# Eight-head attention taken by pairs of heads instead of head by head

**Trace summary.** One profiled execution on the slowest core, in us unless ns is written; L12 is line 12 of the kernel. 1 busy time (PEld: TensorE's weight loads), 2 busy tenths in 40 slices (PEclk: granted clock), 3 DMA queues, 4 the chain that ended last, 5 costly groups with the idle time before them and its releaser, 6 DMA issues.

```text
span 1118.0 us, 24799 instructions
## 1 busy us (share of the span) xinstructions
PE 982.9 (88%) x10183; PEld 652.8 (58%) x10215; DVE 653.7 (58%) x1607; ACT 405.5 (36%) x790; POOL 77.6 (7%) x167
## 2 busy tenths in 40 slices
PE   3879799999999896789888797999999989868995
PEld 2655546666667374448557373566666664652764
DVE  4796846655654436653659685566556542658145
ACT  3632235444453204034345222444445512220531
POOL 2120200000000010000212101000000000100001
PEclk9986999999999999769899699999999999985989
DMA  8000000000000000000010000000000000000000
GB/s 205 4 4 2 0 1 1 1 1 2 1 1 1 1 1 0 1 3 4 1 46 5 1 1 0 1 1 1 2 1 1 2 1 1 1 1 1 4 2 20
DMA packets 14572, 9.12 MB, mean 8 GB/s; under 512 B 5817, under 2 KB 13782, under 8 KB 14454
## 3 DMA queue, kind: packets, MB, share of 16 engines
q1 hardware_dynamic: 14006, 7.40, 2.6%
q10 hardware_dynamic: 256, 0.05, 0.0%
q0 software_dynamic: 192, 0.01, 0.0%
HBM read 6.41 MB, written 1.05 MB: 7 GB/s over the span
## 4 chain that ended last, share of the span: by engine, by line
PE 74%; DVE 16%; ACT 4%; issue 4%; DMA 1%; POOL 1%; SPq 0%; DVEq 0%; POOLq 0%; ACTq 0%
PE PS L519 61%; PE PS L706 5%; PE PS L734 3%; PE PS L732 2%; DVE mx L1580 2%; PE PS L605 2%; DVE bn L1341 1%; ACT arena_q L1211 1%; DVE mx L1398 1%; DVE arena_w L1403 1%; DVE x_tm L1351 1%; POOL rstd L452 1%; DVE arena_q L1414 1%; ACT arena_w L1115 1%; DVE arena_q L1419 1%
## 5 line engine op out<-in xcount | busy, mean ns | idle before, releaser
L519 PE MATMUL PS<-arena_q 128*32 128x64 f32 (+6 forms) x3136 | 320.7, 367 | 19.4 <-ACT arena_q L1053 5.5
L519 PEld LDWEIGHTS PS<-arena_q 128*32 128x32 f32 (+3 forms) x3136 | 162.2, 152 | 149.4 <-issue 103.2
L1053 ACT ACTIVATE arena_w<-PS 128x384 f32<-128x384 f32 (+1 forms) x180 | 95.0, 528 | 193.8 <-PE PS L734 175.8
L1467 DVE TENSOR_REDUCE mx<-PS 128x1 f32<-128x666 f32 x128 | 108.9, 851 | 78.0 <-PE PS L519 75.9
L519 PE MATMUL PS<-arena_w,arena_q 128*64 128x128 f32 (+3 forms) x3200 | 143.2, 264 | 4.6 <-issue 2.5
L519 PEld LDWEIGHTS PS<-arena_w,arena_q 128*64 128x64 f32 (+3 forms) x3200 | 120.4, 125 | 15.1 <-issue 14.5
L1475 DVE COPY arena_w<-PS 128x384 f32<-128x384 f32 x128 | 71.1, 555 | 75.1 <-PE PS L706 75.1
L1151 ACT ACTIVATE arena_w<-PS,nb 128x666 f32<-128x666 f32 x128 | 104.6, 817 | 23.5 <-DVE nb L1468 16.8
L1053 ACT ACTIVATE arena_q<-PS 128x512 f32<-128x512 f32 (+6 forms) x60 | 40.8, 709 | 140.1 <-PE PS L519 133.2
L450 POOL TENSOR_TENSOR veps<-mv,epsilon 128x4 f32<-128x4 f32 x36 | 7.2, 199 | 876.0 <-DVE mv L1345 848.7
L706 PE MATMUL PS<-table,arena_w 128*128 128x128 f32 x384 | 66.4, 282 | 1.4 <-ACT arena_w L1151 1.4
(11 more groups left out here) (252 smaller groups left out, 1397.4 us busy)
## 6 DMA issues: line engine op xcount, KB each, us to landing
x_tm<-in_x SPq DMA_DIRECT2D x4, 256.0 KB, 6.0
c_w<-in_L_ffn_weights SPq DMA_DIRECT2D x2, 512.0 KB, 6.7
out_x<-result SPq DMA_DIRECT2D x4, 256.0 KB, 2.9
table<-in_table SPq DMA_DIRECT2D x1, 834.0 KB, 4.6
arena_w<-in_table SPq DMA_DIRECT2D x1, 576.0 KB, 7.3
b_wkv<-in_L_xattn_Wkv SPq DMA_DIRECT2D x1, 512.0 KB, 7.0
c_tm<-in_ctx SPq DMA_DIRECT2D x4, 77.0 KB
arena_w<-in_L_ffn_W_fc SPq DMA_DIRECT2D x1, 256.0 KB, 5.2
```

The lines of the kernel that those rows point to most:

```text
L519: return pe.matmul(out_, lhsT, rhs, start=start, stop=stop, skip_group_check=True)
L1053: return act.activation(dst, src, ACT.Copy)
L1467: own(s, dve.tensor_reduce(mx[s][:, u:u + 1], PS[s][:, 0:NK], AX, ALU.max))
```

**Timings so far.**

| what | value |
|---|---|
| time, median of 3 | 1121.0 us (1120.38 to 1121.75) |
| the profiled execution's own time | 1119.79 us |
| its span in the trace | 1118.0 us |
| TensorE matmuls busy | 982.9 us, 88% of the span |
| VectorE busy | 653.7 us, 58% |
| ScalarE busy | 405.5 us, 36% |
| granted TensorE clock, mean | 0.93 |
| stretch 200 to 250 us, inside the changed stage: TensorE, VectorE, ScalarE busy | 50.00, 28.50, 24.68 us, clock 1.00 |

**Reference program.**

```python
# latents: x, 512 tokens; context: 154 tokens; h = 8 heads, d = 64
q = (ln @ Wq) * d ** -0.5          # ln, xn: layer norms of the latents and the context
k = concat([rope(xn @ Wk), ln @ Wk])   # 666 keys
v = concat([xn @ Wv, ln @ Wv])
attn = softmax(einsum('bhid,bhjd->bhij', q, k))
out = einsum('bhij,bhjd->bhid', attn, v) @ Wo
x = layernorm(x + out)
```

**Patch.** A unit is now a pair of heads on a query tile, 16 a stream. The scores of both heads lie one behind the other in banks 0 to 2 (1332 columns), and their four products alternate between the row halves. VectorE takes both maxima in one instruction. The twelve transposes go in three rounds of four through bank 3, of which ScalarE copies out two and VectorE one. The value products go into the first 128 columns of bank 2 once the exponentials of the stream's next unit are done, and VectorE copies them out unnormalised. Once a head pair (four tiles) the sums are inverted, spread by four products into bank 3 and multiplied in by one instruction over 512 columns. The two streams are offset by half a unit, and the blocks of one stream are interleaved with those of the other.

```diff
-XU = XH * NT
+XG = XH // 2
+XU = XG * NT
...
-        xPT = [view(a, 0, 4, 6, P) for a in arena_w]
+        xPT = [view(a, 0, 12, P) for a in arena_w]
+        xspread = [view(a, 1536, NT, P) for a in arena_w]
         rot = [view(a, 0, 4, SC) for a in arena_w]
-        xr = [v[:].rearrange("p a b -> p (a b)")[:, 0:P] for v in y]
...
-                def x_turn_a(u, s):
-                    pe.wait_ge(x_exp[s].sem, x_exp[s].at(turn, u + 1))
+                def x_rows(u, s):
+                    hp, t = u // NT, u % NT
                     if u:
-                        pe.wait_ge(x_eb[s].sem, x_eb[s].at(turn, u))
-                    for c in range(3):
-                        m = pe.transpose(bank(s, 2)[:, c * P:(c + 1) * P], xp[s][:, u % 2, c * P:(c + 1) * P], ident)
-                    m.then_inc(x_ta[s].sem, 1)
-                def x_scores(u, s):
-                    hp, t, h = u // 8, u // 2 % 4, u % 2
-                    if u == 0:
+                        pe.wait_ge(x_exp[s].sem, x_exp[s].at(turn, 2 * u))
+                        if u >= 2:
+                            pe.wait_ge(x_po[s].sem, x_po[s].at(turn, u - 1))
+                    else:
                         pe.wait_ge(x_cv[s].sem, x_cv[s].at(turn, 3))
                         pe.wait_ge(x_ca[s].sem, x_ca[s].at(turn, 3))
-                    elif u % 2 == 0 and u >= 4:
-                        pe.wait_ge(x_rc[s].sem, x_rc[s].at(turn, u // 2 - 1))
-                    if u < XU:
+                    def part(h, a, b):
                         r = slice(64 * h, 64 * h + 64)
-                        q = xq[s][r, hp, t * P:(t + 1) * P]
-                        mm(bank(s, 0), q, xk[s][r, hp, 0:S])
-                        m = mm(bank(s, 1)[:, 0:SC], q, xk[s][r, hp, S:NK])
-                    if u % 2 and u >= 3:
-                        pe.wait_ge(x_rs[s].sem, x_rs[s].at(turn, (u - 1) // 2))
-                        m = mm(bank(s, 1)[:, 256:384], spread[s][:], ident)
-                    m.then_inc(x_sc[s].sem, 1)
-                def x_turn_b(u, s):
-                    pe.wait_ge(x_ea[s].sem, x_ea[s].at(turn, u + 1))
-                    p = xp[s][:, u % 2, :]
-                    pe.transpose(bank(s, 2)[:, 0:P], p[:, 3 * P:S], ident)
-                    for c in range(2):
-                        m = pe.transpose(bank(s, 2)[0:CH, (c + 1) * P:(c + 2) * P], p[:, S + c * CH:S + (c + 1) * CH], ident)
-                    m.then_inc(x_tb[s].sem, 1)
-                def x_values(j, s):
-                    hp, t = j // 4, j % 4
-                    pe.wait_ge(x_ea[s].sem, x_ea[s].at(turn, 2 * j + 2))
-                    pe.wait_ge(x_eb[s].sem, x_eb[s].at(turn, 2 * j + 2))
-                    if j:
-                        pe.wait_ge(x_no[s].sem, x_no[s].at(turn, j))
-                    for c in range(6):
+                        return mm(PS[s][:, h * NK + a:h * NK + b], xq[s][r, hp, t * P:(t + 1) * P], xk[s][r, hp, a:b])
+                    part(0, S, NK).then_inc(x_r0[s].sem, 1)
+                    part(1, 2 * BANK - NK, NK)
+                    part(0, 0, S)
+                    pe.wait_ge(x_r0[s].sem, x_r0[s].at(turn, u + 1))
+                    part(1, 0, 2 * BANK - NK).then_inc(x_rw[s].sem, 1)
+                def x_turn(u, r, s):
+                    if r < 2:
+                        pe.wait_ge(x_exp[s].sem, x_exp[s].at(turn, 2 * u + 1 + r))
+                    if r:
+                        pe.wait_ge(x_ea[s].sem, x_ea[s].at(turn, 2 * u + r))
+                    elif u:
+                        pe.wait_ge(x_eb[s].sem, x_eb[s].at(turn, u))
+                        if u % NT == 1 and u > NT:
+                            pe.wait_ge(x_no[s].sem, x_no[s].at(turn, u // NT))
+                    for j in range(4):
+                        h, c = (4 * r + j) // 6, (4 * r + j) % 6
+                        at, n = (c * P, P) if c < 4 else (S + (c - 4) * CH, CH)
+                        m = pe.transpose(bank(s, 3)[0:n, j * P:(j + 1) * P], xp[s][:, h, at:at + n], ident)
+                    m.then_inc(x_tn[s].sem, 1)
+                def x_values(u, part, s):
+                    hp = u // NT
+                    if part == 0:
+                        pe.wait_ge(x_exp[s].sem, x_exp[s].at(turn, min(2 * u + 4, 2 * XU)))
+                        pe.wait_ge(x_ea[s].sem, x_ea[s].at(turn, 2 * u + 2))
+                        pe.wait_ge(x_eb[s].sem, x_eb[s].at(turn, u + 1))
+                    for c in range(3 * part, 3 * part + 3):
                         k = P if c < 4 else CH
                         for h in range(2):
                             col = (2 * hp + h) * 64
-                            m = mm(bank(s, 3)[64 * h:64 * h + 64, t * P:(t + 1) * P], xv[s][0:k, c, col:col + 64],
-                                   xPT[s][0:k, (2 * j + h) % 4, c, :], start=c == 0, stop=c == 5)
-                    m.then_inc(x_pv[s].sem, 1)
+                            m = mm(bank(s, 2)[64 * h:64 * h + 64, 0:P], xv[s][0:k, c, col:col + 64],
+                                   xPT[s][0:k, 6 * h + c, :], start=c == 0, stop=c == 5)
+                    if part:
+                        m.then_inc(x_pv[s].sem, 1)
+                def x_spread(hp, s):
+                    pe.wait_ge(x_iv[s].sem, x_iv[s].at(turn, hp + 1))
+                    pe.wait_ge(x_eb[s].sem, x_eb[s].at(turn, min(NT * hp + NT + 1, XU)))
+                    for t in range(NT):
+                        m = mm(bank(s, 3)[:, t * P:(t + 1) * P], xspread[s][:, t, :], ident)
+                    m.then_inc(x_sp[s].sem, 1)
...
-                for u in range(XU + 2):
-                    for s in both:
-                        if 1 <= u <= XU:
-                            x_turn_a(u - 1, s)
-                        if u != XU:
-                            x_scores(u, s)
-                        if 1 <= u <= XU:
-                            x_turn_b(u - 1, s)
-                        if u >= 3 and u % 2:
-                            x_values((u - 3) // 2, s)
+                x_products(1, 0)
+                x_products(1, 1)
+                x_products(2, 0)
+                x_products(3, 0)
+                x_products(2, 1)
+                x_rows(0, 0)
+                x_products(3, 1)
+                for k in range(2 * XU + 3):
+                    u, s, v, o = k // 2, k % 2, (k - 1) // 2, (k - 1) % 2
+                    if k and u < XU:
+                        x_rows(u, s)
+                    if v % NT == 1 and v > NT:
+                        x_spread(v // NT - 1, o)
+                    if k == 2 * XU + 2:
+                        x_spread(XG - 1, s)
+                    if 1 <= v <= XU:
+                        x_values(v - 1, 0, o)
+                    if 1 <= u <= XU:
+                        x_turn(u - 1, 1, s)
+                    if 1 <= v <= XU:
+                        x_values(v - 1, 1, o)
+                    if 1 <= u <= XU:
+                        x_turn(u - 1, 2, s)
+                    if 0 <= v < XU:
+                        x_turn(v, 0, o)
+                x_spread(XG - 1, 1)
...
-                def x_exp_unit(u, s):
+                def x_exp_head(u, h, s):
                     act.wait_ge(x_nb[s].sem, x_nb[s].at(turn, u + 1))
-                    if u >= 2:
-                        act.wait_ge(x_tb[s].sem, x_tb[s].at(turn, u - 1))
-                    act.activation(xp[s][:, u % 2, :], PS[s][:, 0:NK], ACT.Exp, scale=XD ** -0.5, bias=nb[s][:, u:u + 1],
-                                   accum_out=sums[s][:, u:u + 1]).then_inc(x_exp[s].sem, 1)
-                def x_copy_b(u, s):
-                    act.wait_ge(x_tb[s].sem, x_tb[s].at(turn, u + 1))
-                    if u >= 4:
-                        act.wait_ge(x_pv[s].sem, x_pv[s].at(turn, (u - 4) // 2 + 1))
-                    copy(xPT[s][:, u % 4, 3:6, :].rearrange("p c q -> p (c q)"),
-                         bank(s, 2)[:, 0:3 * P]).then_inc(x_eb[s].sem, 1)
-                def x_copy_rsum(j, s):
-                    if j == XU // 2 - 1:
-                        act.wait_ge(x_sc[s].sem, x_sc[s].at(turn, XU + 1))
-                    if j:
-                        act.wait_ge(x_no[s].sem, x_no[s].at(turn, j))
-                    copy(xr[s], bank(s, 1)[:, 256:384]).then_inc(x_rc[s].sem, 1)
+                    if u:
+                        act.wait_ge(x_tn[s].sem, x_tn[s].at(turn, 3 * u - 1 + h))
+                    j = 2 * u + h
+                    act.activation(xp[s][:, h, :], PS[s][:, h * NK:(h + 1) * NK], ACT.Exp, scale=XD ** -0.5,
+                                   bias=nb[s][:, j:j + 1], accum_out=sums[s][:, j:j + 1]).then_inc(x_exp[s].sem, 1)
+                def x_copy_probs(u, r, s):
+                    act.wait_ge(x_tn[s].sem, x_tn[s].at(turn, 3 * u + r + 1))
+                    if u and r == 0:
+                        act.wait_ge(x_pv[s].sem, x_pv[s].at(turn, u))
+                    copy(xPT[s][:, 4 * r:4 * r + 4, :].rearrange("p c q -> p (c q)"),
```

(132 more changed lines are left out.)

**Forecast.** TensorE was taken to bound the kernel where the change acts. From 1121 us, 66 us saved on score blocks, less 6 us for longer fill and tail, gave 1061 us, 8 times in 10 between 1040 and 1090 us.

**Effect.** Run time went down by 6.0%.

The kernel after takes 1054.1 us in the median of ten runs, against 1122.1 us before: a ratio of 0.9396, 95% interval 0.9365 to 0.9427, so 68 us less. (The 1121.0 us ahead are the median of the first three of those runs before.) The profiled execution took 1061.3 us, with a span of 1059.4 us.

A forecast was written before the change was run, and what follows sets the result against it.

The forecast's parts named there:

- TensorE alone bounds the changed stage: Changed stage: TensorE's blocks follow each other without idle time, some 6.0 us for a pair on a tile, 64 times.
- VectorE and ScalarE about 3.3 us each a pair: Other engines in the changed stage: they follow TensorE, each about 3.3 us in a pair slot of 5 us.
- a pair's scores from 2.64 to 1.6 us: Score block: two heads in different row halves overlap, saving 1.04 us a pair, times 64 gives 66 us.
- an in-order issue of every instruction: Score block: instructions issue in program order across both row halves, so a pair was estimated at 1.6 us.
- Transposes, value products and spread products were taken as unchanged: Rest of TensorE's pair work: numbers stay as they are; rounds of four instead of groups of three save little.
- a longer fill and tail: Start and end of each pass: about 6 us taken off the saving, last spread and normalisation now covering four tiles.
- The way to the other side: Stream chain exceeds two slots, halves overlap little: a pair over 6.0 us, about 1135 us; chance of slower by over 0.2%: 0.06.

**Why the prediction was right, and where its steps missed.**

The main cause of the 68 us is that the score products of the two heads of a pair now run at the same time in the two halves of TensorE's rows. A pair's scores took 2.64 us in two blocks before and take 1.38 us now. With both heads computed in the same row half and all else as in the kernel after, the block took 2.44 us and the kernel 1132.4 us, against 1054.1 us after and 1122.1 us before; the second head's own scores are left out in that kernel, with number and shapes of the instructions unchanged. Over the 64 pairs on a tile of both passes the overlap is worth 64 x 1.06 = 68 us. That this is the measured gain by itself is chance: one score block for two heads instead of two adds 64 x 0.20 = 13 us, and the longer fills of the pipeline at the start of the two passes take 13.5 us away.

- That TensorE alone bounds the changed stage, the cross attention of layer 0, was right, before and after. It was busy in 50.00 of 50 us in both, the time that a pair of heads on a tile takes fell from 6.13 to 4.88 us, and with the maximum cut in two instructions, 0.15 us more of VectorE a pair, the kernel stayed at 1054.4 us. The forecast gave VectorE and ScalarE about 3.3 us each a pair; they were busy for about 3.0 and 2.9 us.
- The forecast took a pair's scores from 2.64 to 1.6 us, 1.04 us saved, from products in four row groups that passed 2464 columns in 0.80 us, and from an in-order issue of every instruction. The overlap was right, the issue wrong: the block takes 1.38 us, so 1.26 us are saved, 1.06 us by the overlap and 0.20 us by having one block instead of two. With the products of one head issued first and those of the other behind them, where strict order would have cost 0.4 us a block or more by the estimate made ahead (1.8 us, without the 0.26 us that the block takes beyond its columns), the block still took 1.38 us and the kernel 1057.3 us. In that run the second head's first product began 0.35 us ahead of a product that stands before it in the program (264.86 and 265.21 us in the trace); whether TensorE changed the order or the instructions already reached it so is not shown. One instruction of 512 columns takes 0.43 us from its start to the next one's, so the 666 columns of one head, in two instructions each, are about 1.1 us, and the block takes only 0.26 us more: it has the length of one half, not of a chain through both. The Trainium skill says in TensorE: Matmul & The Clock Gate, "The mechanism", that matmuls start and end in program order, "strict FIFO, no reordering"; by that rule the block would have grown, and these starts across two row halves differ from it if the instructions lie in TensorE's queue as in the program; the measured block decides. The Trainium skill also says, in TensorEngine Tiling, "Key Properties", that different tiles can load weights and multiply in parallel, and with that the trace agrees.
- Transposes, value products and spread products were taken as unchanged. That was nearly so: 1.70 to 1.61 us, 1.46 to 1.62 us and 0.33 to 0.27 us a pair. The value products grew as they are now given in two parts. Giving them in two parts pays for itself: with the value products in one block, the work from one score block to the next took 5.22 instead of 4.61 us and the kernel 1086.3 us, because TensorE then waited 0.69 us for ScalarE to empty the single bank between two rounds of transposes.
- For a longer fill and tail the forecast took off 6 us, and blamed the last spread and normalisation. Its words, about 6 us for each of the two passes, can be read as 12 us, but its 1061 us is 1121 less 66 plus 6, so 6 us in all. It is 6.8 us a pass, 13.5 us in all, and 6.5 us of a pass lie at the beginning: in the second pass TensorE waits 5.6 us there instead of 0.7 us, and the first blocks behind run at the lower clock, 1.6 us more. In the tail its waits are 0.62 and 0.44 us, before two of 0.65 us. This term was mis-sized in the sum and misplaced.
- The way to the other side, scores, maximum, exponentials, values and copy becoming one chain a stream that fills more than two slots (a slot is the work from one score block to the next), did not come about: in the steady part no row of TensorE's matmuls shows idle time before it.

The two misses cancel in part, which is luck: 64 x (1.25 - 1.04) = 13 us more from the pairs, 7.5 us less in the fills. The forecast of 1061 us lies 7 us above the measured 1054.1 us; the stage itself saved 66.5 us where 60 us had been forecast.

**What to carry to other kernels.**

Where two products contract over 64 rows or fewer and TensorE bounds the stage, put them next to each other in different row halves: here, with 666 columns in each half, the block cost 1.38 us, the 1.1 us of one half and 0.26 us more, and the order of the products inside it did not matter in the two orders tried. This kernel never has the two halves write one bank of PSUM at the same time, by a wait; whether that is needed was not tried, nor were halves of unequal length. To make room for both heads' scores the PSUM banks had to be shared among more uses, so fill every wait for an emptied bank with work of the other stream, and look at the fill of the pipeline, where no such work exists yet and the clock can fall on top.

**What the hardware showed that was not expected.**

- Products of the two row halves started in another order than the program has them: with both products of the first head issued first, the second half's first product started at 264.86 us, one that precedes it in the program at 265.21 us.
- Each further block of a kind of product has a price of its own, 0.16 to 0.20 us here. With equal columns and no overlap, one block of both heads' scores took 2.44 us, two blocks 2.64 us; two blocks of twelve value instructions took 1.62 us, one of twenty-four 1.46 us. The Trainium skill says in TensorEngine Tiling, "Key Properties", that a change of tiling mode drains TensorE, and with that these numbers agree.
- The clock behind nearly the same fill of the first pass was granted at 0.66 over 170 to 175 us after and at 1.00 in the kernel with two maxima, whose stage was 1.4 us shorter in that pass. In the kernel with all scores in one half, whose score blocks are longer, it was 0.50 and 0.51 over 175 to 190 us. What decides between them was not found.
